# Both residuals moved ahead of the projection's low part in a graph attention kernel

## The chip, the cores and the metric

The kernel runs on one core of a Trainium2 chip. The metric is the device time in microseconds; the times below are medians of several runs. A profiled execution is one run of the program recorded by the hardware profiler; its own time is a little longer than the span from the first to the last instruction.

## What is computed

A graph attention layer over x of shape (8, 1024, 256), eight heads of depth 32, with the logarithm of a clipped adjacency added to the logits, then an output projection, a residual and a layer norm. All in float32.

```python
q = (x @ Wq.T + bq)...; k = (x @ Wk.T + bk)...; v = (x @ Wv.T + bv)...   # (b, H, n, 32)
logits = einsum('bhqd,bhkd->bhqk', q, k) / sqrt(DK)
logits = logits + log(clip(adj, ADJ_MIN, None))[:, None, :, :]
attn = softmax(logits, axis=-1)
out = einsum('bhqk,bhkd->bhqd', attn, v).transpose(0, 2, 1, 3).reshape(b, n, d)
out = out @ Wo.T + bo
return layer_norm(x + out, gamma, beta)
```

## The kernel before

The 8192 rows of queries are handled in 32 pairs of two tiles of 128 rows (`PAIRS`; `g` is the pair, `b` its batch, `i` its place among the four pairs of a batch). A pair has 16 units, one for each head and tile, in the fixed order `ORDER`; unit `j` is worked at step `j`. All engines run the same loop over pairs and steps, each with its own instructions written out in order, and wait for one another by semaphores. Nothing is scheduled by a tool: the tuples of step numbers near the top of the file set the order.

What one unit needs: TensorE computes the scores (L534), VectorE turns them into negated logits with a running minimum (L833, custom instruction, three steps ahead), ScalarE takes the exponential in place (L714, two steps ahead). Then the probabilities must be transposed. For 12 of the units TensorE does it in two halves, `a` and `b` (L563), each into one bank of a ring of three PSUM banks, and a half is copied out by ScalarE (L767), or for the `a` halves of steps 4, 5, 11 and 12 by VectorE (L900). The four units of heads 4 and 5 (steps 0, 3, 6, 9) are "turned": VectorE transposes 32 x 32 blocks into `turned_probs` (L848, called the turned copy below), and SyncE regroups them with 16 DMAs per pair into `probs_T` (L331), which start when the turned copy of step 9 has ended; between the eighth and the ninth of them stands a load of `adj` (L319) that waits for the logits of unit 13. The turned copy at step 0 of the next pair waits until all 16 have landed, since `turned_probs` has one buffer.

The same ring of three banks is used for three other things, in the order of `bank_uses`: the broadcast inverse row sums, the two output projections `out` of the previous pair (step 9, L611), and a projection `proj` of the next batch's queries, keys or values (steps 0, 6, 9; L473 or L484), in the 28 pairs of the first seven batches. In front of each use TensorE waits in `ring_free` for whoever empties the bank's previous use. At step 9, a turned unit, the order is `out` 0, `out` 1, `proj`; so the `a` half of step 10 needs the bank of `out` 0, its `b` half that of `out` 1, and the `a` half of step 11 that of `proj`.

An output projection's bank is emptied by VectorE's `residual` (L872), which adds x + bo and writes `resid`. A projection's bank is read twice for queries and keys, by ScalarE (`high_part`, L696) and then by VectorE (`low_part`, L801), or once for values by VectorE (`values_out`, L807). At step 9 it is the queries' in pairs with even i, the values' with odd i. `statistics` (L877) and `mean_variance` (L882) of `resid` follow on VectorE, then GpSimd's layer norm (L959 to L974). GpSimd also clips `adj` (L950) and adds bo to x (L995). VectorE's `split_x` (L786) forms the low part of x at step 12 of odd pairs.

Of the kernel before, what the change touches and what calls it, by code (L numbers as in the profile page):

```python
# [29 lines left out]
QT = 2  # L30
# [35 lines left out]
SPLIT_STEP = 12  # L66
assert OUTS_PAIR * PPB == OUTS * HALVES

RESID_STEPS = (9, 10)
STATS_STEPS = (10, 13)  # L70
VECTOR_TAKES_A = (4, 5, 11, 12)


def unit(j):

    return ORDER[j]
# [6 lines left out]
def turned(j):  # L83

    return unit(j)[0] in TURNED_HEADS
# [25 lines left out]
def evacuator(item):  # L111

    return "vector" if item[0] == "a" and item[1] in VECTOR_TAKES_A else "scalar"
# [15 lines left out]
def bank_of(g, item):  # L129
    return PLACE[g, item] % RING  # L130


def graph_attention(nc, x, xT, adj, wqT, wkT, wvT, woT, bq, bk, bv, bo, gamma, beta, out):
# [10 lines left out]
    with ExitStack() as ctx:  # L144
# [114 lines left out]
        def straight_units(g, j):  # L259
            return (UNITS - TURNED_UNITS) * g + sum(not turned(x) for x in range(j + 1))  # L260
# [514 lines left out]
        def _(dve):  # L775
# [6 lines left out]
            def split_x(raw, b, h):  # L782
                n = HALVES * b + h
                dve.wait_ge(x_hi_ready, n + 1)
                hi, lo = (x_hi1, x_lo1) if raw is x_raw1 else (x_hi, x_lo)
                nc.vector.tensor_tensor(lo[:], raw[:], hi[:].bitcast(F32), ALU.subtract).then_inc(x_lo_ready, 1)  # L786
# [11 lines left out]
            def low_part(dst, hi, bank, n, o):  # L798

                dve.wait_ge(proj_hi_done, 4 * n + o + 1)  # L800
                nc.vector.scalar_tensor_tensor(dst, bank, (bk_col if o < 2 else bqs_col)[:, o % DC:o % DC + 1],  # L801
                                               hi.bitcast(F32), ALU.add, ALU.subtract).then_inc(proj_done, 1)
# [38 lines left out]
            def turn(g, j):  # L841

                head, t = unit(j)
                dve.wait_ge(probs_ready, UNITS * g + j + 1)
                if j == 0 and g > 0:

                    dve.wait_ge(regrouped, REGROUPS * g)
                nc.vector.transpose(turned_probs[:, :, TURNED_HEADS.index(head), :, t, :].rearrange("p g k r -> p k g r"),  # L848
                                    neg_logits[j % LSLOTS][:].rearrange("p (k g r) -> p k g r", k=KT, g=GROUPS)
                                    ).then_inc(turned_ready, 1)  # L850
# [6 lines left out]
            def normalise(g, quad):  # L857

                dve.wait_ge(pv_done, QUADS * g + quad + 1)
                dve.wait_ge(inv_copied, QUADS * g + quad + 1)  # L860
                nc.vector.tensor_tensor(attn_T[quad][:], attn[:, 0:PAIR], inv_bcast[quad][:],  # L861
                                        ALU.mult).then_inc(attn_ready, 1)

            def residual(g, t, first):
                dve.wait_ge(out_proj_ready, QT * g + t + 1)
                if t == 0:

                    dve.wait_ge(x_bo_ready, g + 1)
                    if not first:

                        dve.wait_ge(normed_ready, g)
                nc.vector.tensor_tensor(resid[:, t, :], ring[bank_of(g + 1, ("out", t))][:, 0:D], x_bo[:, t, :],  # L872
                                        ALU.add).then_inc(resid_ready, 1)

            def statistics(g, t):
                dve.wait_ge(resid_ready, QT * g + t + 1)
                nc.vector.bn_stats(stats[:, t, :], resid[:, t, :]).then_inc(bn_step, 1)  # L877
# [6 lines left out]
            def attend(g, b, i, has_prev, has_cur, has_next, projecting):  # L884
                for j in range(UNITS):
                    if j in NORM_STEPS and has_prev:
                        normalise(g - 1, NORM_STEPS.index(j))
                    if has_cur:
                        head, t = unit(j)
                        for half in range(2):  # L890
                            use = ("ab"[half], j)
                            if j == 0 and not has_prev and half == 0:

                                dve.wait_ge(first_stored, 16 * 16)
                            if j in QUAD_FIRST and has_prev and half == 0:

                                dve.wait_ge(pv_done, QUADS * g + QUAD_FIRST.index(j) - 1)
                            if not turned(j) and evacuator(use) == "vector":
                                dve.wait_ge(half_b_ready if half else half_a_ready, straight_units(g, j))
                                nc.vector.tensor_copy(probs_T[head // QH][:, head % QH, half * HK:(half + 1) * HK, t * P:(t + 1) * P],  # L900
                                                      ring[bank_of(g, use)][:, :].rearrange("p (k q) -> p k q", k=HK)
                                                      ).then_inc(vector_evac, 1)
                        if turned(j):
                            turn(g, j)
                    if has_cur:
                        if j + AHEAD < UNITS:
                            logits(g, j + AHEAD)
                        elif has_next:
                            logits(g + 1, j + AHEAD - UNITS)
                    if j == SPLIT_STEP and projecting and i == 1:  # L910
                        split_x(x_raw, b + 1, 1)
                    if j == SPLIT_STEP and i == 3 and b + 2 < B:
                        split_x(x_raw, b + 2, 0)
                    if j in PROJ_STEPS and projecting:
                        n = PROJ_STEPS.index(j)
                        h, o = i // 2, OUTS_PAIR * (i % 2) + n
                        buf, bank = proj_out[o % 2], ring[bank_of(g, ("proj", n))][:, :]
                        if o < 4:
                            low_part(buf[:, 1, :], buf[:, 0, :], bank, HALVES * (b + 1) + h, o)
                        else:  # L920

                            dve.wait_ge(stored[o % 2], 16 * (STORES[-1] * (HALVES * b + h) + STORES[o // 2]))
                            values_out(buf[:, 0, :].bitcast(F32).rearrange("p (s q d) -> p s q d", s=2, q=QUADS),
                                       bank, OUTS * (HALVES * (b + 1) + h) + o + 1)
                    if j in QUAD_LAST and has_cur:
                        inverse(g, QUAD_LAST.index(j))
                    if j in RESID_STEPS and has_prev:
                        residual(g - 1, RESID_STEPS.index(j), g == 1)
                    if j in STATS_STEPS and has_prev:
                        statistics(g - 1, STATS_STEPS.index(j))  # L930
                    if j == STATS_STEPS[-1] + 1 and has_prev:
                        mean_variance(g - 1)
# [95 lines left out]
```

## Time and profile before

| | |
|---|---|
| median of 3 runs | 1253.48 us (1245.76, 1253.48, 1261.0) |
| profiled execution, its own time | 1250.43 us |
| its span | 1248.6 us |
| mean granted TensorE clock | 0.972 |
| TensorE matmul busy | 1123.9 us (90%) |
| VectorE busy | 986.1 us (79%) |
| ScalarE busy | 1053.2 us (84%) |
| GpSimd busy | 431.4 us (35%) |

The three compute engines are all busy for most of the span and wait for each other in small pieces; which wait ends last at a place is read from the timelines. The number in brackets behind a row of a timeline is the engine's idle time in front of it and the instruction that ended it by the profile; where two releases fall together, it may name the wrong one. The granted clock is 1.00 for 2.4 GHz and 0.5 for 1.2 GHz; a mean between them says which share of a stretch ran at either.

### The profile page before, as it was taken

How to read it: one execution, taken by the hardware profiler on the slowest of the kernel's cores; microseconds unless marked ns; L12 is line 12 of the kernel's file. 1: busy time of each engine (PE TensorE's matmuls, PEld its weight loads, DVE VectorE, ACT ScalarE, POOL GpSimd, SP SyncE). 2: the span in 40 equal slices, each digit the busy share in tenths (PEclk: the TensorE clock that was granted, in tenths of full speed). 3: DMA queues.
4: the chain of work that ended last, by engine and by line, in shares of the span. 5: the costliest groups of instructions: out<-in, count | busy, mean ns of one | idle time of the engine just before them, and what ended most of it. 6: DMA issues, size and time to landing. Idle time of an engine off the chain costs nothing.

```text
span 1248.6 us, 24996 instructions
## 1 busy us (share of the span) xinstructions
PE 1123.9 (90%) x9344; PEld 809.5 (65%) x9344; DVE 986.1 (79%) x1716; ACT 1053.2 (84%) x1876; POOL 431.4 (35%) x359
## 2 busy tenths in 40 slices
PE   5599998999989999999989999999999999989996
PEld 5366676666666666676766667666666666656664
DVE  4488887788888878788777888778788787878883
ACT  3498888888888988889888888888889898879994
POOL 2022234443134442234443233442234442144434
PEclk9699999999999999999999999999999999989999
DMA  9885788768886679956798667885778676855543
GB/s 333 306 245 161 239 245 252 219 180 251 262 276 201 195 244 274 266 181 200 247 248 277 193 200 244 251 270 161 235 241 269 209 203 211 254 177 139 141 111 93
DMA packets 157622, 277.95 MB, mean 223 GB/s; under 512 B 15680, under 2 KB 87872, under 8 KB 157504
## 3 DMA queue, kind: packets, MB, share of 16 engines
q1 hardware_dynamic: 157504, 276.36, 73.0%
q8 instruction: 76, 1.25, 0.4%
q14 instruction: 42, 0.34, 0.1%
HBM read 126.36 MB, written 82.84 MB: 168 GB/s over the span
## 4 chain that ended last, share of the span: by engine, by line
PE 35%; DVE 26%; ACT 17%; SPq 8%; DMA 7%; issue 6%; POOL 0%; DVEq 0%; POOLq 0%; ACTq 0%
DVE neg_logits L833 14%; PE attn L592 12%; PE ring L563 11%; ACT neg_logits L714 9%; SPq L331 7%; ACT probs_T L767 6%; PE score L534 5%; DMA probs_T<-turned_probs 5%; DVE turned_probs L848 5%; DVE probs_T L900 3%; PE ring L611 2%; ACT proj_out L696 2%; PE ring L473 1%; DVE proj_out L801 1%; DVE resid L872 1%
## 5 line engine op out<-in xcount | busy, mean ns | idle before, releaser
L833 DVE CUSTOM_DVE_ANT_0 neg_logits<-score,adj_log 128x1024 f32<-128x1024 f32 x512 | 617.1, 1211 | 114.9 <-PE score L534 114.9
L714 ACT ACTIVATE neg_logits<-neg_logits,neg_max 128x1024 f32<-128x1024 f32 x512 | 593.9, 1160 | 55.3 <-DVE neg_max L833 54.3
L563 PE MATMUL ring<-ident,neg_logits 128*128 128x128 f32 x3072 | 464.5, 282 | 62.0 <-DVE resid L872 33.4
L563 PEld LDWEIGHTS ring<-ident,neg_logits 128*128 128x128 f32 x3072 | 360.0, 143 | 213.0 <-issue 86.4
L767 ACT COPY probs_T<-ring 128x512 f32<-128x512 f32 x640 | 356.5, 588 | 84.0 <-PE ring L563 81.8
L534 PE MATMUL score<-k_stack,q_early 128*128 128x512 f32 x768 | 264.8, 433 | 38.4 <-DVE neg_max L833 20.6
L592 PE MATMUL attn<-probs_T,v_sb 128*32 128x256 f32 x4096 | 263.4, 387 | 0.3 <-ACT probs_T L767 0.3
L980 POOL COPY inv_wide<-inv_sum 128x256 f32<-128x256 f32 x64 | 25.5, 399 | 644.3 <-DVE inv_sum L855 644.3
L950 POOL TENSOR_SCALAR adj_log<-adj_log 128x1024 f32<-128x1024 f32 x64 | 177.5, 2775 | 103.6 <-DMA adj_log<-adj 103.6
L592 PEld LDWEIGHTS attn<-probs_T,v_sb 128*32 128x32 f32 x4096 | 114.6, 110 | 90.0 <-issue 36.1
L848 DVE STREAM_TRANSPOSE turned_probs<-neg_logits 128x1024 f32<-128x1024 f32 x128 | 158.7, 1240 | 17.2 <-DMA probs_T<-turned_probs 14.2
L534 PEld LDWEIGHTS score<-k_stack,q_early 128*128 128x128 f32 x768 | 122.5, 192 | 58.6 <-DVE neg_max L833 32.2
L900 DVE COPY probs_T<-ring 128x512 f32<-128x512 f32 x128 | 86.9, 679 | 47.7 <-PE ring L563 47.5
L714 ACT ACTIVATION_READ_ACCUMULATOR neg_logits<-neg_logits,neg_max 128x1 f32 x512 | 101.5, 198 | 0.0
L534 PE MATMUL score<-k_stack,q_late 128*128 128x512 f32 x256 | 94.8, 453 | 0.0
L967 POOL TENSOR_SCALAR normed<-resid,mean_var,rstd 128x256 f32<-128x256 f32 x64 | 78.2, 1229 | 5.7 <-POOL rstd L961 5.6
L611 PE MATMUL ring<-wo,attn_T 128*128 128x256 f32 x256 | 68.8, 392 | 3.8 <-DVE attn_T L861 0.6
L708 ACT ACTIVATE adj_log<-adj_log 128x1024 f32<-128x1024 f32 x64 | 68.3, 1066 | 0.6 <-POOL adj_log L950 0.6
L611 PEld LDWEIGHTS ring<-wo,attn_T 128*128 128x128 f32 x256 | 45.9, 189 | 22.7 <-ACT probs_T L767 15.6
L473 PE MATMUL ring<-x_hi,w_hi 128*128 128x512 f32 x112 | 47.2, 421 | 2.4 <-DVE x_lo L786 2.4
L473 PE MATMUL ring<-x_lo,w_hi 128*128 128x512 f32 x112 | 44.6, 398 | 0.0
L473 PE MATMUL ring<-x_hi,w_lo 128*128 128x512 f32 x112 | 44.1, 394 | 0.0
(59 smaller groups left out, 839.3 us busy)
## 6 DMA issues: line engine op xcount, KB each, us to landing
probs_T<-turned_probs SPq DMA_DIRECT2D x512, 128.0 KB, 4.2
adj_log<-adj SPq DMA_DIRECT2D x64, 512.0 KB, 5.9
k_stack<-k_parts SPq DMA_DIRECT2D x32, 1024.0 KB, 8.3
k_parts<-proj_out SPq DMA_DIRECT2D x56, 512.0 KB, 5.4
q_parts<-proj_out SPq DMA_DIRECT2D x56, 512.0 KB, 5.3
q_early<-q_parts SPq DMA_DIRECT2D x32, 512.0 KB, 5.0
x_raw<-xT SPq DMA_DIRECT2D x16, 512.0 KB, 4.9
q_early<-q_parts SPq DMA_DIRECT2D x32, 256.0 KB, 3.7
```

Source lines behind the costliest of these rows:

```text
L331: sp.dma_start(placed[gr * DK:(gr + 1) * DK, i, :], turned_probs[i * DK:(i + 1) * DK, gr].rearrange("p h k t r -> p (h k t r)")).then_inc( ...
L473: mm = nc.tensor.matmul(bank, wp[w][:, c, m * P:(m + 1) * P], xp[:, c, :], start=(s == 0), stop=(s == len(terms) - 1))
L534: mm = nc.tensor.matmul(score[j % 2][:, n * TOK:(n + 1) * TOK], queries[:, t * P:(t + 1) * P], k_stack[:, head, n * TOK:(n + 1) * TOK], st ...
L563: mm = nc.tensor.transpose(bank[:, k * P:(k + 1) * P], neg_logits[j % LSLOTS][:, kt * P:(kt + 1) * P], ident[:])
L592: mm = nc.tensor.matmul(attn[hh * DK:(hh + 1) * DK, 0:PAIR], v_sb[:, quad, kt, hh * DK:(hh + 1) * DK], probs, start=(kt == 0), stop=(kt == ...
L611: mm = nc.tensor.matmul(ring[bank_of(g + 1, ("out", t))][:, 0:D], attn_T[quad][:, t * P:(t + 1) * P], wo[:, quad, :], start=(quad == 0), s ...
L714: nc.scalar.activation(neg_logits[j % LSLOTS][:], neg_logits[j % LSLOTS][:], ACT.Exp, bias=neg_max[j % LSLOTS][:], scale=-1.0, accum_out=r ...
L767: nc.scalar.copy(probs_T[head // QH][:, head % QH, half * HK:(half + 1) * HK, t * P:(t + 1) * P], ring[bank_of(g, use)][:, :].rearrange("p ...
L833: nc.vector.tensor_tensor_reduce(neg_logits[j % LSLOTS][:], score[j % 2][:], adj_log[(QT * g + t) % ADJ_SLOTS][:], -1.0, NEVER, ALU.add, A ...
L848: nc.vector.transpose(turned_probs[:, :, TURNED_HEADS.index(head), :, t, :].rearrange("p g k r -> p k g r"), neg_logits[j % LSLOTS][:].rea ...
L900: nc.vector.tensor_copy(probs_T[head // QH][:, head % QH, half * HK:(half + 1) * HK, t * P:(t + 1) * P], ring[bank_of(g, use)][:, :].rearr ...
L950: nc.gpsimd.tensor_scalar(tile[:], tile[:], ADJ_MIN, None, ALU.max).then_inc(adj_clipped, 1)
```

## The change

Both residuals are issued by VectorE at step 9, directly behind the logits of that step and ahead of the projection's low part or values. Before, the first stood behind the low part of step 9 and the second behind the logits of step 10. The second statistics go from step 13 to step 11, and with them the aggregation from step 14 to step 12.

```diff
-RESID_STEPS = (9, 10)
-STATS_STEPS = (10, 13)
+RESID_STEPS = (9, 9)
+STATS_STEPS = (10, 11)
...
                         split_x(x_raw, b + 2, 0)
+                    for t in range(QT):
+                        if j == RESID_STEPS[t] and has_prev:
+                            residual(g - 1, t, g == 1)
                     if j in PROJ_STEPS and projecting:
...
                         inverse(g, QUAD_LAST.index(j))
-                    if j in RESID_STEPS and has_prev:
-                        residual(g - 1, RESID_STEPS.index(j), g == 1)
                     if j in STATS_STEPS and has_prev:
```

VectorE's order in pair 2, from the logits of step 9 to the aggregation. Before:

```order
L801 SCALAR_TENSOR_TENSOR proj_out0<-ring1,bqs_col,proj_out0 128x512
L872 TENSOR_TENSOR resid<-ring2,x_bo 128x256
L833 ISA neg_logits1,neg_max1<-score1,adj_log1 128x1024
L833 ISA neg_max1 128x1
L872 TENSOR_TENSOR resid<-ring0,x_bo 128x256
L877 BN_STATS stats<-resid 128x6
L900 COPY probs_T0<-ring1 128x4x128
L833 ISA neg_logits2,neg_max2<-score0,adj_log2 128x1024
L833 ISA neg_max2 128x1
L855 RECIPROCAL inv_sum0<-row_sum0_0 128x8
L900 COPY probs_T1<-ring0 128x4x128
```

The low part (L801) stands first, one residual behind it and the other behind the logits of unit 13. The same place now:

```order
L872 TENSOR_TENSOR resid<-ring2,x_bo 128x256
L872 TENSOR_TENSOR resid<-ring0,x_bo 128x256
L801 SCALAR_TENSOR_TENSOR proj_out0<-ring1,bqs_col,proj_out0 128x512
L833 ISA neg_logits1,neg_max1<-score1,adj_log1 128x1024
L833 ISA neg_max1 128x1
L877 BN_STATS stats<-resid 128x6
L900 COPY probs_T0<-ring1 128x4x128
L833 ISA neg_logits2,neg_max2<-score0,adj_log2 128x1024
L833 ISA neg_max2 128x1
L855 RECIPROCAL inv_sum0<-row_sum0_0 128x8
L877 BN_STATS stats<-resid 128x6
L900 COPY probs_T1<-ring0 128x4x128
```

Both residuals stand ahead of the low part, and the second statistics ahead of the copy of step 12. The orders of TensorE, ScalarE, SyncE and GpSimd are unchanged.

## Rows read from the trace of the kernel before

**Rows 1.** Table of waits: engine line waited for: us, times, longest us.

```profile
PE ring L563 <- DVE resid L872: 33.4, 45, 0.8
...
PE ring L563 <- ACT neg_logits L714: 20.7, 13, 1.6
...
DVE turned_probs L848 <- DMA probs_T<-turned_probs: 14.2, 9, 3.5
```

**Rows 2.** Timeline, TensorE, pair 6, steps 9 to 10: start us, us, instruction [idle].

```profile
292.45 0.62 PE L534 MATMUL score<-k_stack,q_late 128*128 128x512 f32 x2
294.66 0.63 PE L563 MATMUL ring<-ident,neg_logits 128*128 128x128 f32 x4 [1.59 <-ACT neg_logits L714]
296.05 0.66 PE L563 MATMUL ring<-ident,neg_logits 128*128 128x128 f32 x4 [0.76 <-DVE resid L872]
```

**Rows 3.** Timeline, VectorE, pair 6, then the copies opening pairs 7 and 9.

```profile
293.44 0.75 DVE L801 SCALAR_TENSOR_TENSOR proj_out<-ring,bqs_col,proj_out 128x512 fp32r<-128x512 f32 x1 [1.68 <-ACT proj_out L696]
294.10 0.41 DVE L872 TENSOR_TENSOR resid<-ring,x_bo 128x256 f32<-128x256 f32 x1
294.43 1.22 DVE L833 CUSTOM_DVE_ANT_0 neg_logits<-score,adj_log 128x1024 f32<-128x1024 f32 x1
...
308.66 1.23 DVE L848 STREAM_TRANSPOSE turned_probs<-neg_logits 128x1024 f32<-128x1024 f32 x1
...
382.72 1.24 DVE L848 STREAM_TRANSPOSE turned_probs<-neg_logits 128x1024 f32<-128x1024 f32 x1
```

**Rows 4.** Timeline, ScalarE, pair 6, the same place.

```profile
293.30 1.14 ACT L714 ACTIVATE neg_logits<-neg_logits,neg_max 128x1024 f32<-128x1024 f32 x1
...
295.33 0.59 ACT L767 COPY probs_T<-ring 128x512 f32<-128x512 f32 x1 [0.80 <-PE ring L563]
```

**Rows 5.** Timeline, TensorE, pair 15 (odd), step 10.

```profile
629.46 0.63 PE L563 MATMUL ring<-ident,neg_logits 128*128 128x128 f32 x4 [0.81 <-DVE resid L872]
630.85 0.66 PE L563 MATMUL ring<-ident,neg_logits 128*128 128x128 f32 x4 [0.76 <-DVE resid L872]
```

**Rows 6.** Timeline, VectorE: copies opening pairs 4, 14 and 20; pairs 13 and 31, step 9.

```profile
197.26 1.25 DVE L848 STREAM_TRANSPOSE turned_probs<-neg_logits 128x1024 f32<-128x1024 f32 x1 [2.99 <-DMA probs_T<-turned_probs]
...
553.79 0.69 DVE L807 TENSOR_TENSOR proj_out<-ring,bv_row 128x512 f32<-128x512 f32 x1 [1.07 <-PE ring L484]
...
568.96 1.23 DVE L848 STREAM_TRANSPOSE turned_probs<-neg_logits 128x1024 f32<-128x1024 f32 x1
...
796.06 1.25 DVE L848 STREAM_TRANSPOSE turned_probs<-neg_logits 128x1024 f32<-128x1024 f32 x1 [2.12 <-DMA probs_T<-turned_probs]
...
1219.17 0.42 DVE L872 TENSOR_TENSOR resid<-ring,x_bo 128x256 f32<-128x256 f32 x1
```

**Rows 7.** Windows: stretch, length, busy us (x) of PE, PEld, DVE, ACT, POOL, clock, DMA.

```profile
197.26:215.88 18.62, 16.08 (x134) 11.23 (x135) 17.90 (x28) 15.63 (x30) 9.03 (x7) 1.00 0.74 237
216.00:235.50 19.50, 17.16 (x139) 12.52 (x138) 12.16 (x26) 14.48 (x26) 6.08 (x6) 0.91 1.05 320
290.63:308.66 18.03, 15.69 (x139) 11.32 (x138) 12.17 (x26) 14.53 (x26) 6.12 (x6) 1.00 0.99 279
796.06:816.15 20.09, 17.82 (x137) 11.82 (x136) 17.90 (x28) 16.50 (x31) 9.65 (x8) 0.92 0.65 209
1038.73:1058.37 19.64, 17.29 (x139) 12.61 (x138) 12.31 (x27) 14.64 (x26) 6.09 (x6) 0.91 0.96 282
```

**Rows 8.** Regrouping DMAs of pair 8, then of pair 13: issues, times to landing.

```profile
L331 SPq DMA_DIRECT2D probs_T<-turned_probs x16: 507/592/664, 365.0 to 375.2; - x16
...
DMA to landing us min/median/max: 4.8/5.3/5.5
...
L331 SPq DMA_DIRECT2D probs_T<-turned_probs x16: 512/592/1196, 551.7 to 562.6; - x16
...
DMA to landing us min/median/max: 2.3/2.7/4.3
```

**Rows 9.** The line of `x_lo`: duration ns min/median/max.

```profile
L786 DVE TENSOR_TENSOR x_lo<-x_raw,x_hi x16: 1225/1226/1824, 6.2 to 1013.3; 128x1024 fp32r<-128x1024 f32 x16
```

## The prediction

> **What bounds the kernel now.** I read the table of waits first, then the timelines of one pair of each kind, then the DMA view of the regrouping. In the waits [rows 1] the largest stall of TensorE at the transposes into the ring is put down to `resid` (33.4 us in 45 waits); a second one, 20.7 us in 13 waits of 1.59 us, is put down to ScalarE's exponential. The timelines show that the second is the first under another name. In pair 6, TensorE starts the `a` half of step 10 at 294.66 after 1.59 us of idle time [rows 2]. It needs the exponential of unit 10, done long before, and the bank of the first output projection. The first residual ends at 294.10 + 0.41 = 294.51 [rows 3]; an exponential of a later unit, begun at 293.30 and 1.14 us long, ends in the same instant [rows 4], so the nearer release was credited. So all 33.4 + 20.7 = 54 us of TensorE's waits hang on the two residuals.
>
> Why is the residual late? VectorE stands in the low part and waits 1.68 us for ScalarE's high part [rows 3], which waits for six projection matmuls that TensorE runs behind the output projections. With values instead (odd pairs) the same place idles 1.07 us [rows 6]. The finished output projections wait behind an unfinished projection.
>
> Four kinds of pairs must be kept apart, by i, the place in the batch, and by what ends them: the turned copy at step 0 of the next pair waits for the previous regrouping, whose 16 DMAs start when the turned copy of step 9 ends. That chain (SP queue, then landing) doesn't pass through the residuals. In pairs 3, 7, ..., 27 the loads of k are in the same queues and the copy waits for the landing: nearly all of the 14.2 us in nine waits [rows 1]. Elsewhere there is slack. In pair 8 the last of the 16 issues starts at 375.2 and lands at most 5.5 us later, 380.7, against a copy at 382.7 (pair 6, the same stretch without the batch's extra loads, has its copy at 308.66, 18.03 us behind the turned copy of step 9) [rows 3, 8]. In pair 13, 562.6 + 4.3 = 566.9 at most [rows 8]; its copy started at 568.96 [rows 6].
>
> **The change part by part.** Nothing is added or removed, and the instructions of TensorE, ScalarE, SyncE and GpSimd keep their order. VectorE's order changes at three places.
>
> (a) Both residuals go ahead of the low part. They cost 2 x 0.34 us of issue distance (294.10 to 294.43 in [rows 3]). Their operand is ready: in pair 31, which has no projection, the first residual starts at 1219.17 directly behind the logits with no wait [rows 6]. The cover is the idle time of 1.68 us in even pairs and 1.07 us in odd ones; 0.7 us fits under both. So the low part stays where it is, and the logits of unit 13 start 0.33 us earlier because one residual no longer stands in front. If the cover were gone, the edit would cost 0.7 - 0.33 = 0.4 us a pair, 11 us over 28.
>
> TensorE's waits go. Odd pair: 0.81 + 0.76 = 1.57 us [rows 5]. Even pair: 1.59 + 0.76 = 2.35 us [rows 2]; its scores of unit 13 start at 292.45 and take 0.62, so the `a` half could start at 293.1 and not at 294.66. What is late next there? ScalarE: its exponential, begun at 293.30, ends about 294.5, and the copy of the `a` half, now at 295.33 behind 0.80 us of idle time [rows 4], moves to 294.5 only. The copy of the `b` half follows at once instead of behind TensorE's second wait of 0.76 [rows 2], so ScalarE gains 0.80 + 0.76 = 1.56. TensorE's own gain of 2.35 and ScalarE's 1.56 are the ends; TensorE has no other wait up to the next pair's start in that stretch, while ScalarE has small gaps of its own, so I take 2.0. Odd pairs: ScalarE was idle in front of both copies as well, so 1.6 stands.
>
> In the low part's place nothing new is late: TensorE comes to its bank (`a` half of step 11) about 1.8 us after the start of step 10, when the low part has ended.
>
> (b) The second statistics go from step 13 to step 11, the aggregation from 14 to 12: 0.34 us of VectorE moved ahead of its copy of `a` at step 12. That copy is at least a microsecond ahead of its reader after (a), so zero. GpSimd's layer norm may start up to 3 us earlier; the clip in front of it waits for its own DMA. SyncE stores a finished block behind the norm, and that gets earlier too. No one on the path waits for either.
>
> A rule that speaks against this part: the Trainium skill, "SBUF — State Buffer", "Who interferes with whom", says that VectorE and GpSimd share one port pair, and that a VectorE operation with two SBUF inputs waits out a GpSimd operation that reads SBUF. The trace shows such a case in `x_lo`: 1225 ns at the least and 1824 at the most [rows 9], the long ones beside a clip. If all 14 of them in the loop were to meet a moved norm, that would be 14 x 0.6 = 8 us and a time of 1213; the norm stands behind a clip that ends later than `x_lo` does, so I take none of it.
>
> (c) The clock. Nine of the 13 even pairs (4, 10, 12, ..., 26) run part of the stretch from step 9 to the next pair at 1.2 instead of 2.4 GHz: granted 0.91 and 19.6 us, against 1.00 and 18.03 in pair 6 [rows 7]. The fall comes each time right behind the 1.59 and 0.76 us stalls. With the stalls gone, I expect 1.00 in all: 9 x 1.63 = 14.7 us.
> Where TensorE idles for the regrouping, it now gets there earlier and waits longer by 1.6 us: 2.4 to 5.1 us instead of 0.8 to 3.5 in the seven last pairs of a batch. The wait of 2.12 us before 796.06 was followed by 0.92 and 20.09 us, where the wait of 2.99 before 197.26 was followed by 1.00 and 18.62 [rows 6, 7]: 1.47 us for a fall, and no sure one. The clock fell behind two of the seven waits (pairs 19 and 27). I take five of seven now: 3 x 1.5 = 4.5 us lost.
> The Trainium skill, "TensorE: Matmul & The Clock Gate", "HAM oscillation — how this bites in real kernels", has a kernel whose every DMA wait throttles TensorE again. By that, all seven would fall, 3 us more than I take. Here a wait of 2.99 us kept the clock and one of 2.12 lost it, so I stay between.
>
> **The sum.** Each gain is cut off at the regrouping's slack.
> Pairs 1, 5, ..., 25: slack at least 2.1 [rows 8], gain 7 x 1.6 = 11.2.
> Pairs 2, 6, ..., 26: the same slack or more, 7 x 2.0 = 14.0.
> Pairs 4, 8, ..., 24: slack 2.0 less the 0.1 us from landing to copy, 6 x 1.8 = 10.8.
> Pairs 3, 7, ..., 27: nothing, they are bound by landing.
> Last batch: no projection, so no cover and no queue behind it; what is left is that the second residual no longer stands behind the logits. I take two residuals' worth, 0.7 us for the four pairs.
> Clock: +14.7 - 4.5 = 10.2.
> Total 46.9 us, from the profiled execution's 1250.4 (span 1248.6 and 1.8 around it) gives 1203.5. The median of the runs is 3.1 above that execution, and would give 1206.6. Forecast: 1205.
>
> **The rivals.**
> *The regrouping becomes the path earlier.* All loads are now packed into pairs that are 5% shorter, and the landing of 2.3 to 5.5 us [rows 8] grows by 1 us. Then pairs 4, 8, ... gain 0.8, pairs 2, 6, ... 1.6, odd ones 1.2, last ones lose 1: 4.8 + 11.2 + 8.4 - 7 + 10.2 + 0.7 = 28: 1222. For it: landings differ by 2 us between kinds of pairs already. Against it: the issues keep their distance from the turned copy.
> *ScalarE takes the stall over.* The gain of even pairs is only the 0.80 us of ScalarE's first idle time [rows 4], the `b` half waits for its bank, and the clock still falls: 11.2 + 13 x 0.8 - 4.5 = 17: 1234. For it: ScalarE is busy up to 294.5. Against it: TensorE's second wait, 0.76, is for a residual too.
> *Slower: the residuals hold up SyncE.* They now stand ahead of the logits of unit 13, and SyncE waits for those logits to load `adj` between the eighth and ninth DMA of the regrouping. If the output projection or `x_bo` comes late by d, the logits, the ninth DMA and the landing move by d. The floored pairs lose 7d, the others gain only what is left of their slack; gains and losses meet at about d = 2.3 us, and at d = 3 it is 1269. Against it: in pair 31 the operands were there without a wait [rows 6], and the logits of unit 13 now start 0.33 us earlier than before.
>
> **How the numbers follow.** Forecast 0.65 (1193 to 1214: even pairs at 1.56 or 2.35, no or seven falls); earlier regrouping 0.20 (1214 to 1229); ScalarE 0.08; slower by SyncE 0.03; a rest of 0.04, near no change, where TensorE's waits move to places that I don't see. The runs of before spread over 15 us, so 1% (12.5 us) is about what a measurement of this kernel tells from no change. The range 1191 to 1226 holds the first case and most of the second. Faster by over 1% (under 1241): 0.65 + 0.20 + 0.07 = 0.92; within 1%: 0.05; slower: 0.03.
>
> **What would show it.** The waits for `resid` at the ring under 5 us in all, those for the exponential (20.7) nearly gone; VectorE's idle time before the low part down to 1.0 and 0.4 us; granted clock 1.00 in even pairs' second part; the waits of the turned copy for the regrouping up from 14.2 to about 27 us, nearly all in seven pairs; steps 0 to 9 of a pair as long as before, 18.6 us. Wrong would be: landings later by a microsecond, an idle time of VectorE in front of a residual, or the clock falling at other places.

## The result, and the profile after

| | before | after |
|---|---|---|
| median | 1252.88 us (4 runs, 1245.76 to 1261.0) | 1210.3 us (4 runs, 1207.08 to 1222.37) |
| span of the profiled execution | 1248.6 us | 1205.3 us |

The ratio is 0.9676, 95% interval 0.9586 to 0.9765: 3.2% faster. The prediction was 1205 with a range of 1191 to 1226.

The table of waits of the changed kernel, in the same form as [rows 1]:

```profile
PE score L534 <- DVE neg_max L833: 44.5, 23, 5.8
...
DVE turned_probs L848 <- DMA probs_T<-turned_probs: 37.5, 19, 5.8
...
DVE proj_out L801 <- ACT proj_out L696: 14.0, 14, 1.0
...
PEld ring L563 <- ACT probs_T L767: 9.2, 20, 0.8
...
DVE proj_out L807 <- PE ring L484: 5.7, 14, 0.4
```

There is no row left for a wait at the ring for `resid` or for the exponential; both rows of [rows 1] are gone. The wait of the turned copy for the regrouping, 14.2 us in nine waits before, is now 37.5 us in 19, the longest 5.8. VectorE's wait in front of the low part is 14.0 us in 14 waits, 1.0 each, where it was 1.68 [rows 3]. One row grew: the weight loads of the transposes (PEld) wait for ScalarE's copies of the halves 20 times, where before it was

```profile
PEld ring L563 <- ACT probs_T L767: 4.8, 7, 0.8
```

The 13 new waits are one in each even pair, as the next rows show.

TensorE in pair 6, the place of [rows 2]:

```profile
283.99 0.62 PE L534 MATMUL score<-k_stack,q_late 128*128 128x512 f32 x2
284.45 1.03 PE L563 MATMUL ring<-ident,neg_logits 128*128 128x128 f32 x8
285.24 0.71 PE L534 MATMUL score<-k_stack,q_late 128*128 128x512 f32 x2
285.87 1.38 PE L563 MATMUL ring<-ident,neg_logits 128*128 128x128 f32 x8
```

The scores of unit 13 start at 283.99 and both halves of step 10 follow at once, with no bracket. The halves of step 11 (285.87) take 1.38 us where those of step 10 take 1.03: the `b` half starts 0.72 us behind the `a` half and not 0.44. VectorE there ([rows 3] before):

```profile
283.21 0.75 DVE L872 TENSOR_TENSOR resid<-ring,x_bo 128x256 f32<-128x256 f32 x2
284.97 0.75 DVE L801 SCALAR_TENSOR_TENSOR proj_out<-ring,bqs_col,proj_out 128x512 fp32r<-128x512 f32 x1 [1.01 <-ACT proj_out L696]
285.64 1.22 DVE L833 CUSTOM_DVE_ANT_0 neg_logits<-score,adj_log 128x1024 f32<-128x1024 f32 x1
...
287.12 0.68 DVE L900 COPY probs_T<-ring 128x512 f32<-128x512 f32 x1
...
288.96 0.38 DVE L877 BATCH_NORM_STATS2 stats<-resid 128x6 f32<-128x256 f32 x1
```

The two residuals (x2) stand directly behind the logits, the low part still waits, now 1.01 us. The second statistics (288.96) push nothing that anyone waits for, as the run without them moved shows below. And ScalarE ([rows 4] before):

```profile
284.84 1.14 ACT L714 ACTIVATE neg_logits<-neg_logits,neg_max 128x1024 f32<-128x1024 f32 x1
...
285.97 1.06 ACT L767 COPY probs_T<-ring 128x512 f32<-128x512 f32 x2
```

The two copies run as one piece directly behind the exponential, with neither of the two gaps. They can't start before the exponential has ended, at 285.97. The first of them ends at 286.54, and it empties the bank that the `b` half of step 11 needs; this half starts at 286.59. So in even pairs a small part of the stall, about 0.3 us, went over to ScalarE.

Now the windows that answer to [rows 7]: from the turned copy of step 9 to the next pair's first in even pairs 6, 14 and 26, and from that copy to the next step 9 behind pairs 3 and 19.

```profile
192.62:212.45 19.83, 17.28 (x134) 11.96 (x135) 17.91 (x28) 15.38 (x29) 9.01 (x7) 0.91 0.65 213
282.17:297.87 15.70, 15.61 (x139) 11.32 (x138) 11.96 (x27) 14.11 (x26) 3.88 (x4) 1.00 1.01 283
571.05:586.76 15.71, 15.61 (x139) 11.32 (x138) 11.95 (x27) 14.11 (x26) 5.18 (x5) 1.00 0.97 272
767.90:788.50 20.60, 18.05 (x134) 12.24 (x135) 17.90 (x28) 15.87 (x30) 9.72 (x8) 0.83 0.60 192
1001.37:1017.07 15.70, 15.60 (x139) 11.31 (x138) 11.96 (x27) 14.11 (x26) 5.58 (x6) 1.00 0.96 279
```

The even pairs are all at 1.00 and 15.7 us, where they were at 18.03 or, with 0.91, at 19.6. The other two went the other way: 19.83 us at 0.91 behind pair 3 (18.62 at 1.00 before) and 20.60 at 0.83 behind pair 19 (20.09 at 0.92). The cause is in front of them, and pair 11 can stand for the seven last pairs of a batch. Here is its regrouping, below pair 8's ([rows 8] has pair 8 before):

```profile
L331 SPq DMA_DIRECT2D probs_T<-turned_probs x16: 507/594/1627, 356.0 to 367.2; - x16
...
DMA to landing us min/median/max: 4.8/5.6/6.1
...
L331 SPq DMA_DIRECT2D probs_T<-turned_probs x16: 507/594/1741, 460.9 to 472.9; - x16
...
DMA to landing us min/median/max: 5.3/6.4/9.0
```

VectorE's copy that opens pair 12:

```profile
482.02 1.25 DVE L848 STREAM_TRANSPOSE turned_probs<-neg_logits 128x1024 f32<-128x1024 f32 x1 [5.76 <-DMA probs_T<-turned_probs]
```

TensorE's next scores, and its first long group of matmuls behind them:

```profile
484.44 1.22 PE L534 MATMUL score<-k_stack,q_early 128*128 128x512 f32 x2 [5.80 <-DVE neg_max L833]
...
486.44 3.23 PE L592 MATMUL attn<-probs_T,v_sb 128*32 128x256 f32 x40
```

The copy waits 5.76 us for a landing and TensorE 5.80 us for the logits that stand behind the copy. Then the matmuls x40 take 3.23 us, where a like group at the full clock takes 2.4; the stretch from this copy to step 9 has a granted clock of 0.85.

Added up by kind of pair, from the starts and ends of the turned copies in both traces (the time from the end of the copy of step 9 to the start of the next pair's first, unless it says otherwise; gain is positive):

| pairs | before | after | gain | forecast |
|---|---|---|---|---|
| 1, 5, ..., 25 (7) | 121.6 us | 108.5 | 13.1 | 11.2 |
| 2, 6, ..., 26 (7), clock included | 134.3 | 110.5 | 23.9 | 14.0 + 5 x 1.63 = 22.2 |
| 4, 8, ..., 24 (6), clock included | 114.6 | 100.0 | 14.6 | 10.8 + 4 x 1.63 = 17.3 |
| 3, 7, ..., 27 (7) | 135.5 | 137.2 | -1.7 | 0 |
| from the first copy to step 9, behind those seven | 133.7 | 141.2 | -7.5 | -4.5 |
| last batch, both stretches of three pairs | 99.7 | 101.0 | -1.3 | 0.7 |
| all else | | | 2.2 | 0 |
| sum | | | 43.3 | 46.9 |

### The profile page after: what moved, and what is told of

It is laid out like the page before. It is cut to its first block, busy times and chain, and to the rows that moved or that the text cites. A ratio compares the mean times of both kernels' runs of the same rounds, so it can differ in the third digit from the quotient of the medians.

```text
span 1205.3 us, 24996 instructions
## 1 busy us (share of the span) xinstructions
PE 1111.6 (92%) x9344; PEld 803.2 (67%) x9344; DVE 979.9 (81%) x1716; ACT 1048.4 (87%) x1876; POOL 431.2 (36%) x359
## 4 chain that ended last, share of the span: by engine, by line
PE 28%; DVE 22%; SPq 17%; ACT 14%; DMA 12%; issue 6%; POOL 0%; DVEq 0%; POOLq 0%; ACTq 0%
SPq L331 15%; DVE neg_logits L833 11%; PE attn L592 10%; DMA probs_T<-turned_probs 10%; PE ring L563 8%; ACT neg_logits L714 7%; DVE turned_probs L848 6%; PE score L534 5%; ACT probs_T L767 5%; DVE probs_T L900 3%; PE ring L611 2%; PE ring L473 1%; DMA q_parts<-q_out 1%; PE proj L473 1%; ACT proj_out L696 1%
## 5 line engine op out<-in xcount | busy, mean ns | idle before, releaser
L563 PE MATMUL ring<-ident,neg_logits 128*128 128x128 f32 x3072 | 452.7, 278 | 7.6 <-ACT probs_T L767 3.0
L563 PEld LDWEIGHTS ring<-ident,neg_logits 128*128 128x128 f32 x3072 | 354.1, 141 | 147.7 <-issue 95.3
L767 ACT COPY probs_T<-ring 128x512 f32<-128x512 f32 x640 | 352.7, 587 | 30.6 <-PE ring L563 28.9
L592 PE MATMUL attn<-probs_T,v_sb 128*32 128x256 f32 x4096 | 269.2, 394 | 0.4 <-ACT probs_T L767 0.4
L848 DVE STREAM_TRANSPOSE turned_probs<-neg_logits 128x1024 f32<-128x1024 f32 x128 | 158.8, 1240 | 40.8 <-DMA probs_T<-turned_probs 37.5
L534 PE MATMUL score<-k_stack,q_late 128*128 128x512 f32 x256 | 89.0, 428 | 0.0
L968 POOL TENSOR_SCALAR normed<-resid,mean_var,rstd 128x256 f32<-128x256 f32 x64 | 78.0, 1226 | 5.7 <-POOL rstd L962 5.6
L611 PEld LDWEIGHTS ring<-wo,attn_T 128*128 128x128 f32 x256 | 45.9, 189 | 22.7 <-ACT probs_T L767 15.6
```

Source lines behind the costliest of these rows:

```text
L534: mm = nc.tensor.matmul(score[j % 2][:, n * TOK:(n + 1) * TOK], queries[:, t * P:(t + 1) * P], k_stack[:, head, n * TOK:(n + 1) * TOK], st ...
L563: mm = nc.tensor.transpose(bank[:, k * P:(k + 1) * P], neg_logits[j % LSLOTS][:, kt * P:(kt + 1) * P], ident[:])
L592: mm = nc.tensor.matmul(attn[hh * DK:(hh + 1) * DK, 0:PAIR], v_sb[:, quad, kt, hh * DK:(hh + 1) * DK], probs, start=(kt == 0), stop=(kt == ...
L611: mm = nc.tensor.matmul(ring[bank_of(g + 1, ("out", t))][:, 0:D], attn_T[quad][:, t * P:(t + 1) * P], wo[:, quad, :], start=(quad == 0), s ...
L767: nc.scalar.copy(probs_T[head // QH][:, head % QH, half * HK:(half + 1) * HK, t * P:(t + 1) * P], ring[bank_of(g, use)][:, :].rearrange("p ...
```

## The experiments

Each ratio is against the kernel before, timed on the same chip with it.

**The residuals alone.** The statistics stay at steps 10 and 13.

```diff
 RESID_STEPS = (9, 9)
-STATS_STEPS = (10, 11)
+STATS_STEPS = (10, 13)
```

> Both residuals ahead of the low part, the statistics left at steps 10 and 13. My theory (the gain is the residuals' place in VectorE's queue): the same as the changed kernel within 0.5%, a span of 1203 to 1210 us, no TensorE wait for a residual, all seven last pairs of a batch waiting 2.8 to 5.8 us for the regrouping. Rival (the earlier layer norm and its earlier store carry part of the gain): slower than the changed kernel by more than 10 us.

Measured: 1208.06 us, ratio 0.9655 (0.9577 to 0.9734), span 1207.3. The whole gain is there without the statistics.

**The statistics alone**, in the kernel before.

```diff
 RESID_STEPS = (9, 10)
-STATS_STEPS = (10, 13)
+STATS_STEPS = (10, 11)
```

> Only the statistics moved, to steps 10 and 11; both residuals as before, the first behind the low part. My theory: no change against before, a ratio of 0.995 to 1.005, TensorE's waits behind the residuals still 33 plus 21 us. Rival (earlier statistics carry a part): faster by 10 us or more.

Measured: 1253.78 us, ratio 0.9996 (0.9955 to 1.0038). Its table of waits:

```profile
PE ring L563 <- DVE resid L872: 33.4, 45, 0.8
...
PE ring L563 <- ACT neg_logits L714: 20.7, 13, 1.6
...
DVE turned_probs L848 <- DMA probs_T<-turned_probs: 12.6, 7, 3.9
```

The waits at the ring are those of before to the tenth. The earlier layer norm is worth nothing.

**Both residuals at step 9, behind the low part**, in the changed kernel.

```diff
-                    for t in range(QT):
-                        if j == RESID_STEPS[t] and has_prev:
-                            residual(g - 1, t, g == 1)
                     if j in PROJ_STEPS and projecting:
...
                     if j in QUAD_LAST and has_cur:
                         inverse(g, QUAD_LAST.index(j))
+                    for t in range(QT):
+                        if j == RESID_STEPS[t] and has_prev:
+                            residual(g - 1, t, g == 1)
```

> Both residuals at step 9 but behind the low part; statistics at 10 and 11. Theory A (what counts is that the first residual leaves the queue place behind the unfinished projection): odd pairs keep a first wait of 0.81 us and even ones of 1.59, the second wait (0.76) goes, but the logits of unit 13 start 0.34 us later than before; TensorE gains 0.76 minus at most 0.3 a pair, 28 x 0.5 = 14 us, and some of the nine clock falls stay: 1225 to 1240. Theory B (only the step of the second residual counts): as fast as the changed kernel, 1207.

Measured: 1227.2 us, ratio 0.9831 (0.9733 to 0.9929), span 1217.4. TensorE in pair 6:

```profile
288.36 0.61 PE L534 MATMUL score<-k_stack,q_late 128*128 128x512 f32 x2
290.57 1.06 PE L563 MATMUL ring<-ident,neg_logits 128*128 128x128 f32 x8 [1.59 <-ACT neg_logits L714]
291.39 0.72 PE L534 MATMUL score<-k_stack,q_late 128*128 128x512 f32 x2
```

Exactly one wait of two: 1.59 us for the first residual, and then both halves in one piece. The same pair and pair 14 in windows, with the columns of [rows 7]:

```profile
286.54:303.60 17.06, 15.47 (x139) 11.34 (x138) 12.04 (x26) 14.50 (x26) 6.49 (x6) 1.00 0.98 280
577.62:594.68 17.06, 15.47 (x139) 11.34 (x138) 12.05 (x27) 14.51 (x26) 6.16 (x6) 1.00 0.96 273
```

Theory A holds in its main point (1225 to 1240 was its range), B falls. But the second residual's step alone is worth more than A said. The stretch takes 17.06 us, against 18.03: 0.97 us gained where the bracket said 0.76. And the clock is at 1.00 in all 13 even pairs of the profiled execution, though the wait of 1.59 us is still there, where A had some falls left. That the falls hang on both waits together is likely, but not shown: this execution, 1219.25 us at a mean clock of 0.980, is the fastest of four, and two of the others took 1234 and 1237 us at 0.975 and 0.971. Where their clock fell, no trace tells.

**Only the first residual ahead of the low part**, in the changed kernel.

```diff
-RESID_STEPS = (9, 9)
+RESID_STEPS = (9, 10)
```

> The first residual ahead of the low part at step 9, the second at step 10 behind the logits of unit 13; statistics at 10 and 11. Theory (the second residual, which waits for the logits of unit 13 in front of it, is what TensorE reaches last): the first wait (0.81 and 1.59 us) goes, but the `b` half of step 10 then waits for the second residual until 4.4 us (odd) and 5.1 us (even pairs) behind the turned copy, only 0.35 us earlier than before: 1240 to 1250, with most of the clock falls still there. Rival (each residual's wait counts by itself): 1.59 or 0.81 a pair is gained, 1220 or less.

Measured: 1250.37 us, ratio 0.9941 (0.9912 to 0.9971). TensorE in pair 2:

```profile
141.53 0.62 PE L534 MATMUL score<-k_stack,q_late 128*128 128x512 f32 x2
141.98 0.60 PE L563 MATMUL ring<-ident,neg_logits 128*128 128x128 f32 x4
144.79 1.03 PE L563 MATMUL ring<-ident,neg_logits 128*128 128x128 f32 x4 [2.21 <-DVE resid L872]
```

The `a` half goes at once at 141.98, and the `b` half waits 2.21 us for the second residual, which stands behind the logits of unit 13. So the first wait, twice as long in even pairs (1.59 against 0.76), was not the one to remove: without the second, most of it comes back one instruction later. Where the clock stays at 1.00, this stretch of an even pair takes 17.70 us, 0.33 less than before; with the second residual alone at step 9 (the run above) it takes 0.97 less. The half of the change that looks like the larger is worth 0.6% alone, the second residual's earlier step 1.7% (its interval, 0.7 to 2.7, is wide), both together 3.2%.

**What bounds the last pairs of a batch.** In the changed kernel the loads of k for later batches are cut to an eighth; the rest of k_stack keeps the first batch's keys, so the kernel leaves work out.

```diff
-                sp.dma_start(k_stack[:, first:first + count, :].bitcast(F32), rows)...
+                cut = N if b == 0 else P
+                sp.dma_start(k_stack[:, first:first + count, 0:cut].bitcast(F32), rows[:, :, 0:cut])...
```

> The changed kernel with the loads of k of batches 1 to 7 cut to 128 of 1024 tokens; the rest of k_stack keeps the first batch's values, so this leaves work out. Theory (the last pair of a batch is bound by the regrouping's landing, and that is late because the k loads fill the same DMA engines): the turned copy opening the next batch comes 15.4 to 16 us behind the turned copy of step 9 instead of 18.3 to 21.2, its waits for the regrouping fall from 28.9 us in seven pairs to under 4, the clock keeps 2.4 GHz there, and the span falls by 7 x 3.9 + 7 x 1.3 = 36 us to about 1169. Rival (the SyncE queue's own 16 issues set it): the copy still comes 17 us or more behind, span 1190 or more.

Measured: 1166.05 us in a single run, span 1164.3. The turned copy's waits:

```profile
DVE turned_probs L849 <- DMA probs_T<-turned_probs: 7.4, 9, 1.3
```

In pairs 3, 7, ..., 27 the stretch is 15.4 us in the mean and the one behind it 18.6, against 19.6 and 20.2: 7 x (4.2 + 1.6) = 41 us, the difference of the spans. The k loads make the landing late, and it is their bytes rather than their packets: in the 15 us behind the turned copy of step 9 of pair 15, the changed kernel moved 1515 packets and 3.90 MB, this one more packets, 1948, but only 3.54 MB. Whether the number of SyncE's issues counts as well, the next run tells.

**Half of the regrouping issued by GpSimd.** Eight of the 16 DMAs on a queue and semaphore of their own.

```diff
                 for gr in range(GROUPS):
+                    if gr % 2:
+                        continue
                     sp.dma_start(placed[...
...
+            def regroup_half(g):
...
+                for i in range(GROUPS):
+                    for gr in range(1, GROUPS, 2):
+                        nc.gpsimd.dma_start(placed[...]).then_inc(regrouped_pool, 16)
...
                 if has_cur:
+                    regroup_half(g)
                     widen(g, 0)
```

> The changed kernel with eight of the 16 regrouping DMAs of a pair issued by GpSimd, ahead of its first widening, instead of SyncE. Theory (the floor is now SyncE's issues, 10 to 12 us long, plus the landing, which the k loads lengthen): the last issue comes at about 6 us instead of 10 to 12 behind the turned copy, pairs 4, 8, ... lose their waits (5.3 us in all), the last pairs of a batch get shorter by up to 4 us each plus the clock falls: 1165 to 1185 us. Rival (the floor is the k loads' bytes in the DMA engines and not the issues): the landing in the last pairs stays at 18 us or later, and the time within 8 us of the changed kernel; slower if GpSimd's issues hold up its widening or its clips.

Measured: 1211.07 us, ratio 0.9631 (0.9576 to 0.9685), as the changed kernel. SyncE's queue behind pair 15's turned copy, a last pair of a batch:

```profile
604.76 2.95 SPq L334 DMA_DIRECT2D probs_T<-turned_probs  x3
608.18 1.30 SPq L320 DMA_DIRECT2D adj_log<-adj  x1
609.52 5.28 SPq L334 DMA_DIRECT2D probs_T<-turned_probs  x4
614.84 0.58 SPq L377 DMA_DIRECT2D v_scratch<-proj_out  x1
```

Seven issues of SyncE fill the time from 604.8 to 614.8, 1.3 us each at the end; 16 took 11 us in [rows 8]. The table of waits:

```profile
DVE turned_probs L853 <- DMA probs_T<-turned_probs: 29.7, 13, 4.8
```

The waits stay at 29.7 us, and the stretch of the seven last pairs at 19.2 us in the mean, against 19.6. The rival holds for them: not the issues set the landing here but what is in the DMA engines. The equal time hides two effects, though. Pairs 4, 8, ... went from 16.7 to 15.9 us, and the last turned copy of the program ends 6.6 us earlier than in the changed kernel. The end of the program takes 8 us longer: its last GpSimd instruction, a drain, runs from 1194.8 to 1206.6, where the changed kernel ends 2 us behind the issue of its last store. So the split gains 6.6 us inside the loop and loses them there.

**The load of k heads 2 and 3 behind the regrouping**, in the changed kernel, all on SyncE.

```diff
                     load_q_early(g + 1)
-                    if last_of_batch:
-                        load_k(1, b + 1)
...
                 regroup(g, 2)
                 regroup(g, 3)
+                if last_of_batch and has_next:
+                    load_k(1, b + 1)
```

> The changed kernel with the load of k heads 2 and 3 behind the 16 regrouping DMAs, all on SyncE. It is issued about 11 us behind the turned copy and needs about 8 us to land, so the keys are there at 19 us, where the scores of the next pair's step 1 need them at about 17. Theory: the regrouping lands 1 to 2 us earlier, the keys take over as the last to come: 1195 to 1207. Rival (order of issue makes no difference to the landing): the same regrouping waits, and 3 us more per batch for the keys, 1225.

Measured: 1175.07 us, ratio 0.9345 (0.9309 to 0.9382), far faster than I expected. Waits:

```profile
PE score L534 <- DMA k_stack<-k_parts: 12.0, 8, 2.7
...
DVE turned_probs L848 <- DMA probs_T<-turned_probs: 10.0, 10, 2.1
```

One load of 1 MB issued some 11 us later takes 27.5 us of waits for the regrouping away (37.5 to 10.0) and brings the waits for keys to 12.0 us, from 1.1. The theory's direction was right; its size, 1 to 2 us of landing, was not: the stretch in these seven pairs went from 19.6 to 15.6 us.

**The same with half of the regrouping on GpSimd**, the two edits above together.

> The kernel with half of the regrouping on GpSimd, and the load of k heads 2 and 3 of the next batch behind the regrouping instead of ahead of it. Theory (bytes ahead of the regrouping delay its landing): in the last pairs the landing comes 2 us or more earlier than with the split alone, 1160 to 1175 us. Rival: TensorE waits for these keys at the next pair's step 1, and the time is the same as with the split alone or longer.

Measured: 1179.14 us, ratio 0.9381 (0.9334 to 0.9427). The late load works here as well, and the split adds nothing to it in time. Again that is two effects: the last turned copy ends 7.2 us earlier than with the late load alone, and GpSimd's drain takes 11.8 us at the end.

**Head 2 ahead of the regrouping, head 3 behind it.** The load is cut in two, with a semaphore for head 3 that TensorE waits for at unit 10.

```diff
                     if last_of_batch:
-                        load_k(1, b + 1)
+                        load_head(2, b + 1)
...
                 regroup(g, 3)
+                if last_of_batch and has_next:
+                    load_head(3, b + 1)
...
+                if j == HEAD3_FIRST and (b > 0 if isinstance(b, int) else True):
+                    pe.wait_ge(k_loaded_3, 16 * b)
```

> The changed kernel with the load of k heads 2 and 3 cut in two: head 2 ahead of the regrouping as before, head 3 (first read at unit 10) behind it, with a semaphore of its own. Theory (the landing of the regrouping is delayed by the bytes issued ahead of it): half the bytes in front give about half of the 4 us that the late load won, the copies opening a batch wait 1 to 3 us instead of 4.1, and TensorE never waits for keys: 1175 to 1190. Rival (any load there costs the whole delay): 1205 and over.

Measured: 1184.91 us, ratio 0.9424 (0.9401 to 0.9448).

```profile
DVE turned_probs L861 <- DMA probs_T<-turned_probs: 21.5, 16, 2.6
```

Half the bytes in front give 21.5 us of waits, between the 10.0 of none and the 37.5 of all; in the seven last pairs alone it is 11.0, 1.0 and 28.9. The theory holds (1175 to 1190, no new wait for keys): the delay grows with what is issued in front.

**Both heads behind the regrouping, head 2 first**, with a semaphore for head 3 as above.

```diff
                     if last_of_batch:
-                        load_k(1, b + 1)
...
                 regroup(g, 3)
+                if last_of_batch and has_next:
+                    load_head(2, b + 1)
+                    load_head(3, b + 1)
```

> The changed kernel with both heads' loads behind the regrouping, head 2 first and head 3 after it. Theory: the regrouping lands as early as with the late load (15.6 us behind the turned copy), and head 2 lands 1.5 to 2 us earlier than both together did, so TensorE's 12 us of waits for k fall to under 5 and the clock keeps its level at the start of a batch: 1163 to 1173 us. Rival (the two halves share the DMA engines and land together): 1175, as with one load.

Measured: 1168.06 us (1166.04 to 1168.92), ratio 0.9291 (0.9271 to 0.9312), span 1166.0: 7.1% faster than before and the fastest of all that leave nothing out.

```profile
DVE turned_probs L860 <- DMA probs_T<-turned_probs: 8.3, 10, 1.6
...
PE score L546 <- DMA k_stack<-k_parts: 3.0, 3, 1.2
```

The waits for k are down from 12.0 us to 3.0 in three, the stretch behind a batch's start to 18.65 us from 20.0.

**The late load in the kernel before.**

```diff
-                    if last_of_batch:
-                        load_k(1, b + 1)
...
                 regroup(g, 3)
+                if last_of_batch and has_next:
+                    load_k(1, b + 1)
```

> The kernel before, with only the load of k heads 2 and 3 put behind the regrouping. Theory (before, the last pairs of a batch waited 13.4 us for the regrouping, 0.8 to 3.5 each, and TensorE's stalls at the residuals came next): that 13 us and the two clock falls there, 3 us, are gained and no more, since the stalls at the residuals now end these pairs: 1235 to 1242. So the residuals' move is worth 60 us or more with the late load, where it is worth 43 without it. Rival (the late load is worth the same 35 us whatever the residuals do): 1218.

Measured: 1233.37 us, ratio 0.9812 (0.9788 to 0.9835).

```profile
PE ring L563 <- DVE resid L872: 33.4, 45, 0.8
...
PE ring L563 <- ACT neg_logits L714: 20.7, 13, 1.6
...
DVE turned_probs L848 <- DMA probs_T<-turned_probs: 1.6, 2, 1.0
```

By the ratios, the late load is worth 1.9% before the change and 3.4% after it (0.9345 / 0.9676 = 0.966); the change is worth 3.2% without the late load and 4.8% with it (0.9345 / 0.9812 = 0.952). The measured 1233.37 us lies 1.6 below the theory's range and 15 above the rival's figure. Each uncovers a part of the other: in the last pairs the end is the later of TensorE's chain and the landing. Their stretch takes 19.4 us before, 17.4 with the late load alone, 19.6 with the change alone and 15.6 with both.

## Why the prediction was right, by its steps

**The stalls under another name.** Right. Both waits went when the residuals moved, the 20.7 us put down to the exponential too.

**Cover of the low part.** Right: VectorE still waits 1.01 us in front of it in even pairs and 0.4 in front of the values in odd ones. The operands of the residuals were ready. That nothing new is late in the low part's place is nearly right: in even pairs the `a` half of step 11 starts 0.09 us later than it could.

**TensorE's gain per pair.** Right in mechanism, too small in size. I took 1.6 us in odd pairs and 2.0 in even ones. Measured: 17.37 to 15.38 and 18.03 to 15.70, that is 1.99 and 2.33. Two errors went against each other. First, a bracket is smaller than what a wait costs, since the matmuls in front of it are shown longer than the distance at which the next could start: before, the `b` half started 1.39 us behind the `a` half [rows 2, 5], and with both residuals early 0.44 us behind it, a difference of 0.95 where the bracket had 0.76. In the same way the `a` half of an even pair started 2.21 us behind the scores and now starts 0.46 behind them: 1.75 where the bracket had 1.59. Secondly, of these 2.7 us an even pair gets only 2.33, because ScalarE's exponential ends at 285.97, and the copy behind it frees the bank of step 11's `b` half 0.3 us too late. So ScalarE holds the even pairs back, as the forecast said, but by 0.37 us together with the low part's 0.09, and not down to 1.56. The 2.0 between the two ends was a guess that fell between two misjudged ends.

**The statistics.** Right: nothing by themselves, and nothing beside the residuals (1208.06 without them, 1210.3 with them). On the port that VectorE and GpSimd share, the line of `x_lo` in the changed kernel:

```profile
L786 DVE TENSOR_TENSOR x_lo<-x_raw,x_hi x16: 1225/1226/1228, 6.3 to 976.1; 128x1024 fp32r<-128x1024 f32 x16
```

The longest is 1228 ns, where it was 1824 [rows 9]. The Trainium skill, "SBUF — State Buffer", "Who interferes with whom", says that a VectorE instruction with two SBUF inputs contends with a GpSimd instruction that reads SBUF. The trace of before agrees: seven of the 13 `x_lo` of the loop began while a clip ran, and six of these were lengthened, while all others took 1225 to 1227 ns. What moved here was `x_lo` itself, 1.9 us earlier and ahead of the clip in every pair, so a rule that could have cost 8 us gave 1.6 (16 times 1326 ns in the mean before, 1226 now).

**The clock.** Two halves. The even pairs are right: nine falls gone, none left. (The forecast's list of the nine takes in pair 20, which kept 1.00 and 18.02 us; its count is right. The number is one execution's: with the statistics alone it was six.) The start of a batch was the term with the largest miss: I took five of seven falls at 1.5 us, 4.5 us of loss over before; all seven fell, in some pairs for longer than before (0.83 behind pair 19, where it was 0.92), and 7.5 us were lost, and one more fall in the last batch cost the 1.6 us that turn its 0.7 into -1.3. The Trainium skill, "TensorE: Matmul & The Clock Gate", "HAM oscillation — how this bites in real kernels", has a kernel in which every DMA wait throttles TensorE again; with waits of 2.8 to 5.8 us this trace agrees in all seven. Of the 12 shorter waits for the regrouping, 0.25 to 1.65 us, one was followed by a fall. The 11 others kept 1.00.

**The slack of the regrouping.** Nearly right. Pairs 3, 7, ..., 27 gained nothing. Pairs 4, 8, ..., 24 met the landing, as the sum had it, at 16.7 us in the mean instead of my 16.2: pair 8's last issue came 11.4 us behind the turned copy instead of 10.5, and landed at most 6.1 us later instead of 5.5. That is a part, half a microsecond in six pairs, of the rival that the regrouping becomes the path earlier. Of the 37.5 us of waits, where I had 27 nearly all in the seven last pairs, 28.9 are in these, 5.3 in pairs 4, 8, ..., 24, and 3.3 in six other pairs, where I had seen slack (0.50 us each in pairs 9 and 22).

**The rivals.** That ScalarE takes the stall over is refuted as a whole: the gain is not cut to 0.8 us and the clock falls are gone. A part of it, 0.3 us in each even pair, came true. The slower case did not come up, since the logits of unit 13 started 0.33 us earlier than before, as in the forecast. (Its two figures don't follow from the sum's own terms, which cancel at about d = 1.9 us and give about 1280 at d = 3.)

In the sum, 1.9 and 1.7 us too little in pairs 1, 5, ... and 2, 6, ..., 2.7 too much in pairs 4, 8, ..., and 6.7 too much in the last pairs and the last batch; 2.2 in the small rest were not forecast. They nearly cancel, and that the total came within 0.5% of the forecast is in part luck.

## What to carry to other kernels

When an in-order engine waits for one thing with a finished piece of work queued behind it, move the finished piece ahead; price it by the distance between the starts of the waiting engine's instructions, not by the idle time shown, and move all pieces that guard the next banks together, since the last one decides (the first alone gave 0.6%, the second 1.7%, both 3.2%). Then look at the next engine: here ScalarE took back 0.3 us of 2.7. Before such a change, look for the chain that doesn't pass through it: here a regrouping by DMA held seven pairs at their old length, and with its waits gone the kernel was 35 to 42 us faster still. And look at what is issued in front of a latency-bound transfer: putting one 1 MB load behind it was worth as much as the change itself.

## What the runs showed of the hardware that I had not expected

The landing of the small regrouping DMAs goes with the bytes issued ahead of them: stretches of 19.6 us with the 1 MB load in front, 17.0 with half of it, 15.6 with none. A second issuing queue didn't change that. In pair 15 SyncE's last four issues became longer, 1.3 us each instead of 0.6.

The clock fell behind two waits of TensorE of 1.59 and 0.76 us close together, in nine of 13 even pairs before and in six of 13 with the statistics alone, and in six of 13 behind a single one of 2.21 us. It didn't fall in any of the 13 behind 1.59 us alone, in the one execution that was profiled.

A VectorE subtraction with two SBUF inputs that begins while a GpSimd clip runs isn't held until the clip's end, 2.77 us behind its start. In the trace of before, `x_lo` took 1824 ns when it began 0.29 us behind the clip's start, 1683 at 0.43, 1472 at 0.64, 1328 at 0.79 and 1225 at 0.92, against 1226 alone. Where it was lengthened, the time since the clip's start and the extra time add up to 0.88 to 0.90 us, and the clip went on for 1.9 us more.
